# Sixteen-head attention: query and key rows laid out through a DRAM copy in place of placing products and masks

## The chip, the cores and the metric

One core of one Trainium2 chip. The metric is device time in microseconds (us) of one execution. The kernel before has a median of 1054.1 us over 3 runs (1053.83 to 1055.47).

## The reference, cut to what matters

The input is x, 8 batches of 512 tokens with 128 columns. Four blocks follow each other, each added to x: attention over chunks of 32 keys, a feed-forward with 8 experts of which each token takes 2, attention with 16 heads of 8 columns, and the same feed-forward again. The change is in the third block:

```python
qkv = jnp.einsum('nsd,ed->nse', x, qkv_w) + qkv_b
qkv = qkv.reshape(N, S, H, 3, hd).transpose(3, 0, 2, 1, 4)   # H = 16, hd = 8
q, k, v = qkv[0] * hm, qkv[1] * hm, qkv[2] * hm
energy = jnp.einsum('nhqd,nhkd->nhqk', q, k)
attention = jax.nn.softmax(energy / jnp.sqrt(jnp.float32(hd)), axis=-1)
out = jnp.einsum('nhqk,nhkd->nhqd', attention, v)
```

All of it is float32.

## The kernel before

The program has four stages, in the order of time: chunk attention of all batches with the routing for the first feed-forward (0 to about 196 us), the first feed-forward (to 328 us), the heads (328 to 876 us), the second feed-forward and the stores. Every engine has a stream of its own, written out by hand, and they meet at semaphores. SyncE (SP) issues the plain transfers, GpSimd (POOL) the indirect ones: scatters of routed rows (`scatter`, L1118) and gathers of expert results (`gathered`, L1135).

The heads run batch by batch (`heads_batch`), each as 16 steps, every step in two halves; a place in a batch is written (step, half). The 16 heads fall into 4 groups g of 4 heads hh, and the 512 tokens into 4 tiles t; a step is one pair (g, t). Per step TensorE (PE) does, in this order:

- 4 scores (`score`, L1538), 128 queries by 512 keys, which serve only to find the row maxima. They run LEAD = 6 steps ahead, into 3 banks of PSUM in turn. VectorE (DVE) reduces each to a column of maxima (`maxima`, L681).
- 4 products of keys with queries (`keys`, L1558), whose exponentials ScalarE (ACT) takes (`exponentials`, L970).
- the products with the values of the step before (`values`, L1570).
- one piece of side work at fixed places, all of it through the one bank 7. Before each piece `side_free` waits until whoever read the last one is done.

To keep float32 precision in a faster format, q and k are split into a high part (`qh`, `kh`, by ACT) and a low part (`ql`, `kl`, by POOL in `split`, L1201 and L1203). The operands of score and keys hold three copies of the 8 columns of each head, 32 rows to a head: high, high, low for queries (`qp`), high, low, high for keys (`kp`), and rows ONE and ONE + 1 for the maxima. `kp` holds one version of the group for each head hh, with the rows of the other three heads at zero. Both lie in `room`, which the chunk stage and the first feed-forward use for `shifted`, `expd`, `place`, `gel`, `prod`, `acts` and `yrow`.

How `qp` and `kp` are filled for group g of the next batch: `place_rows` (L1528, L1529) multiplies a 0/1 matrix `placer` with the high and the low part, two products for the queries (part 0) and two for the keys (part 1), into bank 7. ACT copies the one to `qp` and the other, with the ones added, to `krow` (L959), in `placed`. POOL's `placed` multiplies `krow` with 4 masks into `kp` (L1209, 4 operations), and then scales the values of the group into `va` (L1216). Groups 0 and 1 are placed at (7, 0) to (9, 1), group 2 at (12, 0) and (12, 1), all for the next batch, and group 3 at (0, 0) and (0, 1) for the present one (`LATE`). PE waits for the operands in `group_placed`, LEAD steps ahead of the group's first step: group 0 of the next batch at step 10, group 1 at step 14, groups 2 and 3 at steps 2 and 6 of the next batch.

For the next batch PE also does, at fixed places (`prepare_at`): the transposes of the normalised rows at (3, 1), which ACT copies to `xt_in`; the products for q at (4, 1) and k at (5, 1); the values at (6, 0). `max_rows` (L1545, L1547) turns the maxima into rows at (2, 1), (6, 1), (10, 1) and (14, 1). For the batch before (`finish_at`): `to_rows` at (1, 0), transposes at (3, 0), the output product at (4, 0), the routing from (10, 0) on. In batches 0 to 4 DVE adds expert results at (7, 0) to (8, 1) (`combine`, L485).

At the start SP loads x of the first two batches, the feed-forward weights `wgate` and `wdown`, the matrix `place` (L271), and then alternates fills of the DRAM buffer `xs` (2 MB each, L275) with the loads of the later batches. DVE takes the statistics of batch 2 inside its work on batch 0 (`input_statistics`, L350).

Of the kernel before, what the change touches and what calls it, by code (L numbers as in the profile page):

```python
# [20 lines left out]
B = 8  # L21
# [45 lines left out]
def build(nc, d, out):  # L67
    with ExitStack() as ctx:
# [31 lines left out]
        placer = sb("placer", [P, 4, G, P], F32R)  # L100
# [57 lines left out]
        with (nc.sbuf_tensor("shifted", [P, T, S], F32) as shifted, nc.sbuf_tensor("expd", [P, T, S], F32) as expd,  # L158
              nc.sbuf_tensor("place", [P, 4, G, P], F32) as place, nc.sbuf_tensor("gel", [P, 2, 2, HID], F32) as gel,
              nc.sbuf_tensor("prod", [P, 2, 2, HID], F32) as prod, nc.sbuf_tensor("acts", [P, 2, S], F32) as acts,  # L160
              nc.sbuf_tensor("yrow", [P, 2, T, P], F32) as yrow):
            pass
        room = sb("room", [P, 5 * T, S], F32R)
        attn = sb("attn", [P, T, CHUNK])
# [17 lines left out]
        krow = sb("krow", [P, S], F32R)  # L182
# [12 lines left out]
        names = """x_loaded early_loaded w_loaded place_loaded placer_ready ffw_loaded consts_ready passed stat_in stat_ff mv_in mv_ff var_in var_ff rstd_in rstd_ff top_ready pool_link half_ready rs_ready rws_ready wh_ready wl_ready wd_ready zeros_ready filled_0 filled_1 filled_2 filled_3 filled_rest  # L195
# [6 lines left out]
            bnormed bxt_ps bxt_ready bqkv_ps qv_ready qh_ready ql_ready va_ready krow_ready kp_ready qp_ps qp_ready  # L202
# [48 lines left out]
        def _(sp):  # L251
# [19 lines left out]
            sp.dma_start(place[:, :, :, :], d["place"]).then_inc(m["place_loaded"], 16)  # L271
# [19 lines left out]

            def row_of(q, k):
                group, j = ff_group(q)
                return sp.value_load(table[0:1, group, 0, j + k:j + k + 1])

            def rows_in(q):

                group, j = ff_group(q)
                if j == 0:
# [5 lines left out]
                    if group == 0:  # L305
                        sp.wait_ge(m["filled_3"], 16)
                        sp.wait_ge(m["filled_rest"], 16 * 8)
# [18 lines left out]
            for f in range(2):  # L326
# [16 lines left out]
        def _(dve):  # L343
# [392 lines left out]
            def prepare_at(b, at):  # L736
# [8 lines left out]
                if at == (6, 0):  # L745
# [16 lines left out]
            def ahead_beside(s):  # L762
# [11 lines left out]
                if s == 37:  # L774
                    prepare_at(0, (6, 0))
# [30 lines left out]
        def _(act_e):  # L806
# [105 lines left out]
            act_e.wait_ge(m["place_loaded"], 16)  # L912
            copy(placer[:, :, :, :], place[:, :, :, :]).then_inc(m["placer_ready"], 1)
# [843 lines left out]
```

## Time and profile before

The profiled execution took 1053.06 us, of which the span from the first to the last instruction is 1051.3 us.

| | before |
|---|---|
| median of 3 runs | 1054.1 us (1053.83 to 1055.47) |
| the profiled execution | 1053.06 us |
| its span | 1051.3 us |
| mean granted TensorE clock | 0.931 |
| busy: PE, DVE, ACT, POOL | 911.4, 719.4, 620.4, 567.2 us |
| moved by DMA | 69.90 MB |

A matmul's busy time overlaps that of its neighbours, so what an operation on PE costs is read from start to start of successive instructions, not from its duration. PEld is the loading of weights. A bracket in a timeline row tells how long the engine was idle before the row and what ended that. Times in brackets after an engine's name in the text are positions in the span.

### The profile page before, as it was taken

How to read it: one execution, taken by the hardware profiler on the slowest of the kernel's cores; microseconds unless marked ns; L12 is line 12 of the kernel's file. 1: busy time of each engine (PE TensorE's matmuls, PEld its weight loads, DVE VectorE, ACT ScalarE, POOL GpSimd, SP SyncE). 2: the span in 40 equal slices, each digit the busy share in tenths (PEclk: the TensorE clock that was granted, in tenths of full speed). 3: DMA queues.
4: the chain of work that ended last, by engine and by line, in shares of the span. 5: the costliest groups of instructions: out<-in, count | busy, mean ns of one | idle time of the engine just before them, and what ended most of it. 6: DMA issues, size and time to landing. Idle time of an engine off the chain costs nothing.

```text
span 1051.3 us, 16796 instructions
## 1 busy us (share of the span) xinstructions
PE 911.4 (87%) x4978; PEld 602.6 (57%) x4978; DVE 719.4 (68%) x1808; ACT 620.4 (59%) x1329; POOL 567.2 (54%) x679
## 2 busy tenths in 40 slices
PE   4687766798998999999899998899999998999960
PEld 2345444687886555555555555455555545888850
DVE  3788987456456887877787877876867754654642
ACT  4677654463453677767666676666766775544420
POOL 1557767372555557557668577266374412125565
PEclk9878876799998999999999999999999999999985
DMA  8990001243431000000000000001000001334442
GB/s 312 403 342 33 19 16 39 62 125 89 128 94 31 11 11 21 1 13 26 4 21 21 3 27 13 1 18 33 1 21 1 21 1 45 85 104 125 125 140 73
DMA packets 76150, 69.90 MB, mean 66 GB/s; under 512 B 8864, under 2 KB 61472, under 8 KB 75680
## 3 DMA queue, kind: packets, MB, share of 16 engines
q1 hardware_dynamic: 67008, 51.44, 15.1%
q0 software_dynamic: 8192, 16.79, 5.3%
q8 instruction: 45, 0.74, 0.3%
q10 hardware_dynamic: 864, 0.60, 0.2%
q14 instruction: 41, 0.34, 0.1%
HBM read 26.86 MB, written 41.94 MB: 65 GB/s over the span
## 4 chain that ended last, share of the span: by engine, by line
PE 60%; DVE 16%; POOL 12%; issue 5%; ACT 3%; DMA 2%; SPq 1%; POOLq 0%; DVEq 0%; ACTq 0%
PE banks L1538 9%; PE banks L1570 9%; PE banks L1558 8%; PE banks L1484 7%; POOL xs L1118 4%; PE banks L1458 4%; PE banks L1460 3%; PE banks L1459 3%; PE banks L1470 3%; PE banks L1272 3%; DMA res<-in_x 2%; POOL room L1209 2%; DVE mpad_odd L681 2%; DVE res L485 2%; PE banks L1528 2%
## 5 line engine op out<-in xcount | busy, mean ns | idle before, releaser
L970 ACT ACTIVATE wstage<-banks 128x512 f32<-128x512 f32 x512 | 276.3, 600 | 122.5 <-PE banks L1558 121.5
L1538 PE MATMUL banks<-room 128*128 128x512 f32 x512 | 224.7, 445 | 10.5 <-DVE mpad_odd L681 8.1
L1558 PE MATMUL banks<-qpm,room 128*128 128x512 f32 x512 | 202.6, 399 | 1.3 <-ACT wstage L970 1.2
L1209 POOL TENSOR_TENSOR room<-krow,cols 128x512 fp32r<-128x512 f32 x128 | 129.8, 1046 | 118.5 <-ACT krow L959 118.5
L681 DVE TENSOR_REDUCE mpad_even<-banks 128x1 fp32r<-128x512 f32 x256 | 163.7, 683 | 39.3 <-PE banks L1538 37.9
L681 DVE TENSOR_REDUCE mpad_odd<-banks 128x1 fp32r<-128x512 f32 x256 | 163.4, 683 | 34.7 <-PE banks L1538 32.8
L1135 POOL DMA_INDIRECT ybuf<-ys,yslots x128 | 122.0, 953 | 97.7 <-DMA ys<-yrow 48.4
L1538 PEld LDWEIGHTS banks<-room 128*128 128x128 f32 x512 | 99.3, 194 | 71.2 <-DVE mpad_odd L681 35.5
L1570 PE MATMUL banks<-wstage 128*32 128x512 f32 x1024 | 138.1, 612 | 2.0 <-issue 2.0
L1118 POOL DMA_INDIRECT xs<-xn_ff,slots x96 | 93.9, 978 | 68.7 <-issue 51.2
L649 DVE TENSOR_TENSOR prod<-banks,gel 128x512 f32<-128x512 f32 x84 | 57.8, 689 | 94.0 <-ACT gel L932 93.9
L1558 PEld LDWEIGHTS banks<-qpm,room 128*128 128x128 f32 x512 | 97.2, 191 | 22.7 <-ACT wstage L970 8.3
L932 ACT ACTIVATE gel<-banks 128x512 f32<-128x512 f32 x84 | 50.2, 597 | 97.2 <-PE banks L1460 97.1
L1484 PE MATMUL banks<-wd,acts 128*128 x672 | 88.9, 275 | 0.4 <-DVE yrow L656 0.2
L1484 PEld LDWEIGHTS banks<-wd,acts 128*128 128x128 f32 x672 | 81.6, 192 | 1.2 <-issue 1.1
L1458 PE MATMUL banks<-wh,xh 128*128 x168 | 74.2, 442 | 0.0
L485 DVE SCALAR_TENSOR_TENSOR res<-ybuf,wtok,res 128x128 f32<-128x128 f32 x128 | 50.4, 441 | 24.1 <-DMA ybuf<-ys,yslots 24.0
L1459 PE MATMUL banks<-wh,xl 128*128 x168 | 66.6, 396 | 0.0
L1460 PE MATMUL banks<-wl,xh 128*128 x168 | 66.5, 396 | 0.0
L1064 POOL TENSOR_TENSOR rstd_in<-mv_in,consts 128x4 f32<-128x4 f32 x16 | 3.2, 199 | 98.7 <-DVE mv_in L357 98.7
L1470 PE MATMUL banks<-ident,prod 128*128 128x128 f32 x336 | 50.7, 273 | 4.9 <-DVE prod L649 3.1
L848 ACT ACTIVATE expd<-banks,nmax 128x32 f32<-128x32 f32 x256 | 47.4, 342 | 12.2 <-DVE nmax L516 12.2
(185 smaller groups left out, 1548.0 us busy)
## 6 DMA issues: line engine op xcount, KB each, us to landing
xs<-yrow SPq DMA_DIRECT2D x9, 2048.0 KB, 13.9
xin<-xs SPq DMA_DIRECT2D x168, 64.0 KB
ys<-yrow SPq DMA_DIRECT2D x42, 256.0 KB, 2.3
res<-in_x SPq DMA_DIRECT2D x8, 256.0 KB, 5.8
wstage<-in_wgate SPq DMA_DIRECT2D x1, 2048.0 KB, 10.0
ybuf<-ys,yslots POOLq DMA_INDIRECT x128
out<-res SPq DMA_DIRECT2D x8, 256.0 KB, 3.2
xs<-yrow SPq DMA_DIRECT2D x3, 512.0 KB, 9.3
```

Of the source, the lines that this page charges most:

```text
L681: dve.tensor_reduce(mpad[group % 2][:, at % T, hh, ONE:ONE + 1], scored[:, :], AX.X, ALU.max, negate=True).then_inc(m["sc_max"], 1)
L970: act_e.activation(eb[:, n % EBUFS, h * S:(h + 1) * S], bank[KEY_BANKS[key % 3]][:, :], ACT.Exp, scale=SCALE_B).then_inc(m["st_exp"], 1)
L1118: pool.indirect_dma_start(xs, bass.IndirectOffsetOnAxis(ap=slots[:, col:col + 1], axis=0), routed_rows(n)[:, t, :], None).then_inc(m[f"sca ...
L1135: pool.indirect_dma_start(ybuf[:, n % 2, t * 2 + c, :], None, ys[k], bass.IndirectOffsetOnAxis(ap=yslots[:, col:col + 1], axis=0)).then_in ...
L1209: pool.tensor_tensor(kp[:, hh, g, :], krow[:, :], cols[:, 6 + hh:7 + hh].to_broadcast([P, S]), ALU.mult).then_inc(m["kp_ready"], 1)
L1458: pe.matmul(to, high, w_high, start=True, stop=False)
L1459: pe.matmul(to, low, w_high, start=False, stop=False)
L1460: last = pe.matmul(to, high, w_low, start=False, stop=True)
L1484: last = pe.matmul(to, acts[:, p % 2, (2 * k + c) * P:(2 * k + c + 1) * P], w, start=c == 0, stop=c == 1)
L1538: pe.matmul(bank[SCORE_BANKS[n % 3]][:, :], qp[:, g, t * P:(t + 1) * P], kp[:, hh, g, :], start=True, stop=True).then_inc(m["sc_ps"], 1)
L1558: pe.matmul(bank[KEY_BANKS[n % 3]][:, :], kp[:, hh, g, t * P:(t + 1) * P], qpm[:, g % 2, :], start=True, stop=True).then_inc(m["st_ps"], 1)
L1570: last = pe.matmul(bank[6][32 * hh:32 * hh + 32, :], va[:, t, g * GH + hh, :], eb[:, n % EBUFS, (hh % 2) * S:(hh % 2 + 1) * S], start=t == ...
```

## The change

- `place_rows`, `placer`, `krow`, the two ACT copies in `placed` and the masks of POOL's `placed` are gone, at all places. So are the load of `place` and its conversion by ACT.
- Two DRAM buffers hold the layout: `qd`, 4 groups of 128 rows by 512, and `kd`, 4 groups of 128 rows by 4 heads by 512. At the start, after the fills of `xs`, SP copies the ones and zeros of `kone` (a new input, 1 MB) into each group of `kd`, and zeros into `qd`.
- For every batch and group SP issues 6 copies of 32 rows by 512 (64 KB) from `qh`, `ql`, `kh`, `kl` into those buffers (`heads_out`). Before group 0 it waits for both high and both low parts.
- POOL then loads `qp` of a group with one transfer of 256 KB (`queries_in`) and `kp` with one of 1 MB (`keys_in`). The values are scaled as before (`values_placed`).
- `split` stands ahead of `finish_normalised` on POOL. ACT's copies to `qh` and `kh` wait for the copies out of the batch before.
- `prepare_at` moves: the transposes from (3, 1) to (2, 1), q and k to (3, 1) and (4, 1), the values to (5, 1), the copy to `qh` to (4, 0) and to `kh` to (5, 0).
- `gel` and `prod` leave `room` and have a place of their own.

```diff
-PLACED = {(7, 0): (0, 0), (7, 1): (0, 1), (8, 1): (1, 0), (9, 1): (1, 1), (12, 0): (2, 0), (12, 1): (2, 1)}
-LATE = ((0, 0), (0, 1))
-EARLY_PLACED = {38: (7, 0), 39: (7, 1), 40: (8, 1), 41: (9, 1)}
+COPIES = 6
...
+        def key_copy(g, c):
+            pitch = 32 * GH * S + S
+            rows_of = kd[g * P * GH * S:g * P * GH * S + GH * pitch].rearrange("(h x) -> h x", x=pitch)
+            return rows_of[:, 0:32 * GH * S].rearrange("h (r x) -> h r x", x=GH * S)[:, c * HD:(c + 1) * HD, 0:S]
+        def query_copy(g, c):
+            return query_rows(g).rearrange("(h r) s -> h r s", r=32)[:, c * HD:(c + 1) * HD, :]
...
-            sp.dma_start(place[:, :, :, :], d["place"]).then_inc(m["place_loaded"], 16)
...
+            for g in range(G):
+                sp.dma_start(key_rows(g), d["kone"]).then_inc(m["placed_cleared"], 16)
+                sp.dma_start(query_rows(g), zeros).then_inc(m["placed_cleared"], 16)
+            def heads_out(b, g):
+                of_group = slice(g * 32, (g + 1) * 32)
+                if g == 0:
+                    sp.wait_ge(m["qh_ready"], 2 * b + 2)
+                    sp.wait_ge(m["ql_ready"], 2 * b + 2)
+                if b:
+                    sp.wait_ge(m[f"q_in_{g}"], 16 * b)
+                    sp.wait_ge(m[f"k_in_{g}"], 16 * b)
+                for c, part in enumerate((qh, qh, ql)):
+                    sp.dma_start(query_copy(g, c), part[of_group, :].bitcast(F32)).then_inc(m[f"placed_{g}"], 16)
+                for c, part in enumerate((kh, kl, kh)):
+                    sp.dma_start(key_copy(g, c), part[of_group, :].bitcast(F32)).then_inc(m[f"placed_{g}"], 16)
...
+                if f == 0:
+                    for g in range(G):
+                        heads_out(0, g)
                 rows_out(q1 - 2)
                 rows_out(q1 - 1)
+                if f == 0:
+                    for b in range(1, B):
+                        for g in range(G):
+                            heads_out(b, g)
...
-            copy(placer[:, :, :, :], place[:, :, :, :]).then_inc(m["placer_ready"], 1)
...
-                    copy(qp[:, g, :], bank[7][:, :]).then_inc(m["qp_ready"], 1)
...
-                    act_e.activation(krow[:, :], bank[7][:, :], ACT.Identity, bias=cols[:, 6 + GH:7 + GH]).then_inc(m["krow_ready"], 1)
...
-                pool.wait_ge(m["krow_ready"], b * G + g + 1)
-                for hh in range(GH):
-                    pool.tensor_tensor(kp[:, hh, g, :], krow[:, :], cols[:, 6 + hh:7 + hh].to_broadcast([P, S]), ALU.mult).then_inc(m["kp_ready"], 1)
...
+            def queries_in(b, g):
+                if b:
+                    pool.wait_ge(m["qpm_ps"], (b - 1) * G + g + 1)
...
+                pool.wait_ge(m[f"placed_{g}"], 16 * COPIES * (b + 1))
+                pool.dma_start(qp[:, g, :], query_rows(g)).then_inc(m[f"q_in_{g}"], 16)
+            def keys_in(b, g):
+                if b:
+                    pool.wait_ge(m["st_ps"], ((b - 1) * STEPS + (g + 1) * T) * GH)
...
+                pool.wait_ge(m[f"placed_{g}"], 16 * COPIES * (b + 1))
+                pool.dma_start(kp[:, :, g, :], key_rows(g)).then_inc(m[f"k_in_{g}"], 16)
...
             def heads_batch(i, finish, prepare):
+                keys_in(i, G - 1)
                 if prepare:
                     heads_normalised(i + 1)
-                placed(i, G - 1)
+                values_placed(i, G - 1)
...
+                if prepare:
+                    split(i + 1)
                 if finish:
                     finish_normalised(i - 1)
                 if prepare:
-                    split(i + 1)
-                    placed(i + 1, 0)
-                    placed(i + 1, 1)
-                if prepare:
-                    placed(i + 1, 2)
+                    values_placed(i + 1, 0)
+                    queries_in(i + 1, 0)
+                    keys_in(i + 1, 0)
+                    queries_in(i + 1, 1)
+                    queries_in(i + 1, 2)
+                    keys_in(i + 1, 1)
+                    values_placed(i + 1, 1)
+                    queries_in(i + 1, 3)
+                    keys_in(i + 1, 2)
+                    values_placed(i + 1, 2)
...
-                pe.wait_ge(m["qp_ready"], b * G + g + 1)
-                pe.wait_ge(m["kp_ready"], (b * G + g + 1) * GH)
+                b, g = b + g // G, g % G
+                pe.wait_ge(m[f"q_in_{g}"], 16 * (b + 1))
+                pe.wait_ge(m[f"k_in_{g}"], 16 * (b + 1))
...
             def prepare_at(b, at):
-                if at == (3, 1):
+                if at == (2, 1):
                     side_free()
                     pe.wait_ge(m["bnormed"], b + 1)
                     transposes(bank[7], xn["in"]).then_inc(m["bxt_ps"], 1)
                     side_used("bxt_ready", b + 1)
```

## Rows read from the trace of the kernel before

**Rows 1.** The page: busy time by engine, and the chain by engine

```profile
PE 911.4 (87%) x4978; PEld 602.6 (57%) x4978; DVE 719.4 (68%) x1808; ACT 620.4 (59%) x1329; POOL 567.2 (54%) x679
...
PE 60%; DVE 16%; POOL 12%; issue 5%; ACT 3%; DMA 2%; SPq 1%; POOLq 0%; DVEq 0%; ACTq 0%
```

**Rows 2.** Busy time of one steady batch: PE, PEld, DVE, ACT, POOL, clock, DMA share, GB/s

```profile
540.10:608.30 68.20, 64.14 (x355) 36.74 (x354) 53.07 (x125) 46.71 (x89) 45.43 (x51) 1.00 0.05 16
```

**Rows 3.** Groups by line: first products of the query placings on PE, masks on POOL

```profile
L1528 PE MATMUL banks<-qh,placer 128*128 128x512 f32 x32 | 15.1, 471 | 11.9 <-POOL ql L1201 11.9
...
L1209 POOL TENSOR_TENSOR room<-krow,cols 128x512 fp32r<-128x512 f32 x128 | 129.8, 1046 | 118.5 <-ACT krow L959 118.5
```

**Rows 4.** Waits of PE: us in total, times, longest us

```profile
PE banks L1528 <- POOL ql L1201: 11.9, 5, 2.4
```

**Rows 5.** Timeline of PE, batch 3 steps 7 and 8, batch 4 step 7

```profile
573.83 0.47 PE L1528 MATMUL banks<-qh,placer 128*128 128x512 f32 x1 [2.43 <-POOL ql L1201]
...
574.38 0.40 PE L1538 MATMUL banks<-room 128*128 128x512 f32 x1
...
578.86 0.39 PE L1528 MATMUL banks<-qh,placer 128*128 128x512 f32 x1
...
579.31 0.39 PE L1538 MATMUL banks<-room 128*128 128x512 f32 x1
...
642.05 0.47 PE L1528 MATMUL banks<-qh,placer 128*128 128x512 f32 x1 [2.42 <-POOL ql L1201]
```

**Rows 6.** Timeline of PE, batch 5 step 0, batch 6 step 7

```profile
682.70 0.80 PE L1538 MATMUL banks<-room 128*128 128x512 f32 x1 [3.11 <-DVE mpad_odd L681]
...
783.04 0.47 PE L1528 MATMUL banks<-qh,placer 128*128 128x512 f32 x1 [2.27 <-POOL ql L1201]
...
783.82 0.63 PE L1558 MATMUL banks<-qpm,room 128*128 128x512 f32 x1
```

**Rows 7.** Timeline, batch 3, around (2, 1) and (3, 1): POOL, PE, ACT

```profile
550.14 1.04 POOL L1100 TENSOR_TENSOR xn_in<-xn_in,rstd_in 128x512 f32<-128x512 f32 x1
...
550.72 0.39 PE L1545 MATMUL banks<-room,identr 128*128 128x512 f32 x1
...
554.84 0.60 PE L1272 MATMUL banks<-ident,xn_in 128*128 128x128 f32 x4
...
555.60 0.60 ACT L813 ACTIVATE xt_in<-banks 128x512 f32<-128x512 f32 x1
```

**Rows 8.** Timeline of DVE, batch 3, steps 7 to 10

```profile
574.81 1.29 DVE L681 TENSOR_REDUCE mpad_odd<-banks 128x1 fp32r<-128x512 f32 x2 [2.24 <-PE banks L1538]
...
587.23 1.29 DVE L681 TENSOR_REDUCE mpad_even<-banks 128x1 fp32r<-128x512 f32 x2 [1.16 <-PE banks L1538]
```

**Rows 9.** Timeline of POOL, then of PE at (10, 1), batch 3

```profile
562.21 0.97 POOL L1118 DMA_INDIRECT xs<-xn_ff,slots  x1 [0.31 <-issue]
...
573.65 1.28 POOL L1203 TENSOR_TENSOR kl<-kt,kh 128x512 fp32r<-128x512 f32 x1
...
587.73 0.41 PE L1545 MATMUL banks<-room,identr 128*128 128x512 f32 x1
```

**Rows 10.** Timelines of POOL, SP and PE where the feed-forward hands over to the heads

```profile
315.17 1.28 POOL L1203 TENSOR_TENSOR kl<-kt,kh 128x512 fp32r<-128x512 f32 x1 [2.74 <-ACT kh L813]
...
317.09 0.36 SPq L317 DMA_DIRECT2D ys<-yrow  x1
...
328.76 0.94 PE L1538 MATMUL banks<-room 128*128 128x512 f32 x3 [1.57 <-POOL room L1209]
```

**Rows 11.** DMA issues: count, KB each, median us from issue to landing

```profile
ys<-yrow SPq DMA_DIRECT2D x42, 256.0 KB, 2.3
...
wstage<-in_wdown SPq DMA_DIRECT2D x1, 1024.0 KB, 11.9
place<-in_place SPq DMA_DIRECT2D x1, 1024.0 KB, 13.9
```

**Rows 12.** Timeline of DVE, chunk attention of batch 0

```profile
27.99 0.87 DVE L350 BATCH_NORM_STATS2 stat_in<-res 128x6 f32<-128x128 f32 x4 [5.78 <-DMA res<-in_x]
```

More of the change, by code:

```diff
@@ L948, in feed_forward @@
                     beside(s)
-            def placed(b, g, part):
-                act_e.wait_ge(m["qp_ps"], b * 2 * G + 2 * g + part + 1)
-                if part == 0:
-                    copy(qp[:, g, :], bank[7][:, :]).then_inc(m["qp_ready"], 1)
-                else:
-                    if not (at_first(b) and g == 0):
-                        act_e.wait_ge(m["kp_ready"], (b * G + g) * GH)
-                    act_e.activation(krow[:, :], bank[7][:, :], ACT.Identity, bias=cols[:, 6 + GH:7 + GH]).then_inc(m["krow_ready"], 1)
             def exponentials(i, s, pair):
@@ L1000, in prepare_at @@
                                      scale=cols[:, 4:5]).then_inc(m["qv_ready"], 1)
+                if at == (4, 0):
+                    act_e.wait_ge(m["qv_ready"], b * 2 + 1)
+                    if b:
+                        for g in range(G):
+                            act_e.wait_ge(m[f"placed_{g}"], 16 * COPIES * b)
+                    copy(qh[:, :], qv[:, :]).then_inc(m["qh_ready"], 1)
                 if at == (5, 0):
-                    act_e.wait_ge(m["qv_ready"], b * 2 + 1)
-                    copy(qh[:, :], qv[:, :]).then_inc(m["qh_ready"], 1)
-                if at == (6, 0):
                     act_e.wait_ge(m["qv_ready"], b * 2 + 2)
+                    if b:
+                        for g in range(G):
+                            act_e.wait_ge(m[f"placed_{g}"], 16 * COPIES * b)
                     copy(kh[:, :], kv[:, :]).then_inc(m["qh_ready"], 1)
-                if at in PLACED:
-                    placed(b, *PLACED[at])
             def heads_batch(i, finish, prepare):
@@ L1017, in heads_batch @@
                         finish_at(i - 1, at)
-                    if at in LATE:
-                        placed(i, G - 1, half)
                     if prepare:
@@ L1248, in _ @@
             split(0)
-            placed(0, 0)
-            placed(0, 1)
-            pool.wait_ge(m["acts_ps"], 2 * FF_QUADS[0][1])
-            placed(0, 2)
-            pool.wait_ge(*stored_rows(FF_QUADS[0][1] - 2))
-            pool.wait_ge(*stored_rows(FF_QUADS[0][1] - 1))
+            for g in range(G - 1):
+                queries_in(0, g)
+                keys_in(0, g)
+            queries_in(0, G - 1)
+            for g in range(G - 1):
+                values_placed(0, g)
             heads_batch(0, False, True)
@@ L1619, in prepare_at @@
             def prepare_at(b, at):
[L1620 removed]
+                if at == (2, 1):
                     side_free()
@@ L1656, in heads_batch @@
                         finish_at(i - 1, at)
-                    if at in LATE:
-                        place_rows(i, G - 1, half)
                     if prepare:
@@ L1704 @@
 _INS = ("x", "wq", "wk", "wv", "wo", "wqb", "wkb", "wvb", "wfc", "cols", "rows", "rw", "pes", "wgate", "wdown",
-        "ident", "own", "iota", "place", "count", "grid")
+        "ident", "own", "iota", "kone", "count", "grid")
 def kernel(L0_attn_a_x, L0_attn_a_Wq, L0_attn_a_bq, L0_attn_a_Wk, L0_attn_a_bk, L0_attn_a_Wv, L0_attn_a_bv, L0_attn_a_Wo,
@@ L1723 @@
     of_head = [p // 32 == h for h in range(GH)]
-    place = np.zeros((P, 4, G, P), np.float32)
-    for part, copies in enumerate(((0, 1), (2,), (0, 2), (1,))):
-        for c in copies:
-            for h in range(H):
-                for j in range(HD):
-                    place[h * HD + j, part, h // GH, h % GH * 32 + c * HD + j] = 1
+    kone = np.broadcast_to(np.stack([one_rows & h for h in of_head], 1)[:, :, None], (P, GH, S)).astype(np.float32)
     count = np.stack([p[:, None] < p[None, :], np.ones((P, P), bool)], 1)
```

71 lines of the change are left out of this document (33 added, 38 removed).

## The prediction

> **What bounds the kernel now.** I read the page first. PE is busy 87% of the span and carries 60% of the chain of waits, POOL 12% though it is busy half the time [rows 1]: so POOL sits on the path somewhere, by order rather than by load. Next the busy times of one steady batch of the heads. Of 68.2 us PE is busy 64.1 at full clock, DVE 53.1, ACT 46.7, POOL 45.4, and the DMA engines 5% [rows 2]. There PE is the bound, and what is taken from its stream comes off the time, as long as DVE (15 us below) and ACT keep up. That batch repeats: the placing at (7, 0) of batch 3 starts at 573.83 and that of batch 4 at 642.05, 68.2 us later [rows 5]. The 4 us that PE idles have one main cause in the list of waits: the placing of the queries waits for `ql` from POOL, 5 times, 11.9 us in all [rows 4]. Those are batches 2 to 6, 2.3 to 2.4 us each [rows 5, 6]. POOL is late there because `split` stands behind eight scatters and `finish_normalised`.
>
> **The placings leave PE.** There are 32 of queries [rows 3] and as many of keys, 64 pairs of products. From the start of a pair to the start of the next score takes 0.55 us at (7, 0) (573.83 to 574.38) and 0.45 at (8, 1) (578.86 to 579.31) [rows 5]; I take 0.5. Six pairs belong to the first batch and run before the heads, where other things decide (below). Batches 0 to 6 have 8 pairs each and batch 7 has 2, 58 pairs, 29.0 us, all on the path. With them goes the wait for `ql`: 11.9 us. PE then has no reader of `ql` at all; it meets the copies only at step 10. One wait of 2.27 us, in batch 6, was followed by products of 0.63 us where they take 0.40, the lower of the clock's two levels (1.2 GHz in place of 2.4) [rows 6]; at some 0.2 us more per product and seven products behind it that is 1.3 us, which should go too. Bounds 0 and 1.7.
>
> **What DVE keeps.** In batches 0 to 4 DVE adds expert results in steps 7 and 8 and is busy almost without a break until its idle 1.16 us before 587.23; the 2.24 us before 574.81 are PE's wait for `ql` passed on [rows 8]. When that wait and four pairs (2.0 us) go from PE, DVE has only the 2.24 us and the values' addition (0.6 us, moved half a step ahead) to give: 2.8 against 4.4. Scores may run 3 banks ahead, 1.2 us more than now, so 0.4 us per batch stays behind, 2.0 in all. In batch 5 PE waits 3.11 us for DVE in step 0 [rows 6], which is at the block table; the pair at (0, 0) lies ahead of that wait and its 0.5 us goes into it. Sum: 2.5 us lost, bounds 0 and 10 (DVE decides in all of steps 7 to 10, 2 us for each of five batches).
>
> **A new wait at (2, 1).** The transposes of the next batch's rows move to (2, 1), right ahead of `max_rows` in the same bank. Two things follow. `xn_in` is ready at 551.18 (550.14 + 1.04), while PE reaches `max_rows`, the same place, at 550.72 [rows 7]: 0.5 us too late, with the last signal 0.55. Both sides hang on `to_rows` at (1, 0), so removing the pairs at (0, 0) and (0, 1) moves them together; POOL's new `keys_in` ahead of the normalisation is one issue, in time in which POOL is idle. Then `max_rows` must wait until ACT has copied the transposes out. At (3, 1) that copy ends at 556.20 (555.60 + 0.60), 1.36 us after the transposes' start at 554.84, of which PE itself needs 0.4 [rows 7]: 0.95 us of idle. Together 1.5 us in each of batches 0 to 6, 10.5 us. Queued behind are the scores and keys of step 3, so DVE and ACT wait as well, and nothing fills the hole. Bounds: 0 (if ACT and POOL run ahead), and 3 us per batch (if ACT still has two exponentials to do, 0.55 each, before the copy).
>
> **The transfers.** SP issues 24 copies of 64 KB per batch at 0.36 to 0.4 us each [rows 10], some 10 us of a queue that has nothing else to do in the heads; 1.5 MB out and 5 MB in per batch against a DMA share of 5% [rows 2]. POOL loses 16 masks of 1.046 us per batch [rows 3] and gains 8 transfers. Only indirect ones are in the trace, 0.97 us with 0.31 before it [rows 9]; I take 1.3 each, 10.4 against 16.8 us. The cost of a 1 MB load isn't shown by any row of its own. From below: 256 KB land after 2.3 us. From above: 13.9 us, with 3 MB queued ahead. `place` (1 MB) was issued 0.4 us behind `wdown` (1 MB) and landed 13.9 against 11.9 us after its issue: 2.4 us per MB [rows 11]. I take 2.4 + 2.3 = 4.7 us.
>
> Is a group there when PE asks? `kl` ends at 574.93 today [rows 9]. Ahead of it go `finish_normalised` (some 5.3 us; its two large operations are like the one of 1.04 [rows 7]) and 4 masks (4.2 us [rows 3]): about 565.4. Six copies: 2.4 + 2.3 us, 570.1. POOL is then done with `finish_normalised` and the values at 571.2, issues two loads until 573.8, and the keys are in at 578.5. PE asks at the start of step 10, which is 3.2 us ahead of the 587.73 of (10, 1) [rows 9], 584.5; less 3.5 us that it is now earlier (1.0 for (0, 0) and (0, 1), 2.4 + 1.6 in steps 7 to 9, less 1.5), 581. Margin 2.5 us. The other groups ask later by 4 steps each and their buffers come free in between; each has over 5 us. So I cost the loads at nothing in the batches, with 1 us of lateness costing 7.
>
> Here a rule of the Trainium skill bears. "DMA: Bandwidth & Descriptors", section "Why a DMA increments its semaphore by 16 and not by 1", says that a transfer issued from SP is spread over as many engines, up to 16, as divide the slowest dimension of both sides. For the copies (32 on one side, 4 heads on the other) that would be 4 engines. No row here shows such a transfer; as an estimate from the page it makes the six copies some 1.4 us longer, which the margin just holds in the batches and which would put the hand-over below at 2.3 us in place of 0.9.
>
> **From the feed-forward to the heads.** Here the chain is new. `kl` ends at 316.45; SP's rows of the 18th quad are out at 317.45 and `heads_out` follows; PE's first score started at 328.76, after the masks [rows 10]. Now: 317.45 + 2.4 + 2.3 = 322.2, two issues 2.6, the load 4.7: 329.5, with the signal 329.7. That is 0.9 us later. PE's earlier end (four pairs, 2 us) is hidden by this wait. The scores that follow go at DVE's pace, so the two pairs among them are worth nothing.
>
> **The start.** DVE waits 5.78 us for x of batch 2 [rows 12], whose transfer lies behind `place` and a fill. Without `place` it lands 2.4 us earlier [rows 11], and DVE's work on batch 0 moves up by as much: 2.4 us gained, bounds 0 and 2.5. ACT's conversion of `place` ran while ACT had nothing to do. The filling of `kd` and `qd` comes behind all loads of x and has 100 us until the first feed-forward.
>
> **Sum.** 29.0 + 11.9 + 1.3 - 2.5 - 10.5 - 0.9 + 2.4 = 30.7 us. The profiled execution took 1053.06, so 1022.4; its time lies 1 us below the median of the runs, within their spread. I forecast 1022 us, with 1014 to 1030 from the small bounds.
>
> **Rivals.** (a) DVE takes over: it decides in steps 7 to 10 of five batches, 7.5 us less gained, 1030 us; for it speaks that it idles only 3.4 us there, against it that PE was almost never held by it. (b) No new wait at (2, 1), because POOL and ACT get ahead: 10.5 us more, 1012 us; against it speaks that both are driven by PE's own stream. (c) The new holes bring the clock down as the one in batch 6 did: waits of 2.4 us did so once in five, so seven times 1.7 to 3.4 us would be 1034 to 1046 us; but each new hole is 1.5 us and cut in two by the transposes. (d) The other side: the keys of group 0 come late at step 10. If a 1 MB load behaves like the 13.9 us of [rows 11], it is 9.2 us slower than I take, 6.7 beyond the margin, in 7 batches 47 us, and 9 at the hand-over: over 1070 us. It decides from 7.2 us for a load, and makes the kernel slower than before from about 11.2. Against it: those 13.9 us were queue, and the engines are idle here. A page would make it worse: the Trainium skill, "SBUF — State Buffer", section "SBUF: two separate sides", has transfers issued from GpSimd held up while VectorE runs in a mode that takes the shared port, since GpSimd can't write their descriptors. The indirect ones take 0.97 us beside a DVE that is busy 78% of the batch, so here no such hold shows. A mild form, 1 to 3 us late, gives 1029 to 1043. (e) PE's stream is not what decides and the time stays: hardly, as PE's waits in a batch sum to 4 us.
>
> **Chances.** Forecast 0.57, (a) 0.12, (b) 0.09, (c) 0.06, (d) mild 0.09, (d) to the point of slower 0.05, (e) 0.02. The range of 1011 to 1038 holds the forecast, (a), (b) and the nearer parts of (c) and mild (d). 0.2% is about what a measurement of this kernel tells from no change: faster 0.93, same 0.02, slower 0.05.
>
> **What would show it.** In the changed kernel's profile: a steady batch of some 63 us; no L1528 in the waits of PE; a wait of PE at (2, 1) for `xn_in` of about 0.5 us and one for the ACT copy of about 0.9, 7 times each; no wait of PE for a load in the heads; POOL's busy time down by 50 us; DVE's wait for x of batch 2 at 3.4 us. The forecast is wrong if the product behind `group_placed` waits for a DMA in each batch, if the granted clock falls in the heads, or if DVE ends PE's waits in steps 7 to 10 by more than a microsecond.

## The result and the profile after

| | before | after |
|---|---|---|
| median | 1054.6 us (1053.83 to 1055.47) | 1040.0 us (1036.79 to 1041.82) |
| profiled execution, span | 1053.06, 1051.3 us | 1039.73, 1037.9 us |
| rows of the 18th quad ready (copied out on SP) | 317.1 | 319.3 |
| first score | 328.8 | 335.7 |
| first and last product of keys | 345.9, 874.1 | 352.8, 860.1 |

The ratio is 0.9859, 95% interval 0.9841 to 0.9878: 14.6 us faster, where I had forecast 32 and no less than 16. The last three rows of the table are positions in the span, from the timelines. They split the 13.4 us that the span lost: the stages up to the 18th quad (a block of 512 feed-forward rows) +2.2, from there to the first keys (28.8 before, 33.5 after) +4.7, the heads from first to last keys (528.2, then 507.3) -20.9, the rest +0.6. The sum of my prediction put against this: -2.4, +0.9, -29.2, 0.

The page of the kernel after, busy time by engine, and the chain by engine (before: [rows 1]):

```profile
PE 891.3 (86%) x4850; PEld 583.0 (56%) x4850; DVE 704.7 (68%) x1808; ACT 586.0 (56%) x1264; POOL 475.0 (46%) x615
...
PE 63%; DVE 20%; issue 5%; POOL 4%; ACT 3%; DMA 3%; SPq 1%; POOLq 0%; DVEq 0%; ACTq 0%
```

POOL has lost 92 us of work and fell from 12% of the chain to 4%; DVE rose from 16% to 20%. One steady batch (stretch, busy PE, PEld, DVE, ACT, POOL, clock, DMA share, GB/s; before: [rows 2]):

```profile
541.50:605.90 64.40, 61.33 (x339) 33.89 (x338) 50.40 (x125) 42.84 (x81) 33.85 (x43) 1.00 0.37 123
```

It takes 64.4 us in place of 68.2, where I had expected some 63, and the DMA engines are busy 37% of it in place of 5%. The list of PE's waits (us in total, times, longest) is the view that tells most (before: [rows 4]):

```profile
PE banks L1580 <- issue: 8.1, 7, 1.6
PE banks L1580 <- DMA room<-kd: 7.8, 1, 7.8
...
PE banks L1587 <- ACT xt_in L852: 4.8, 7, 0.7
...
PE banks L1322 <- POOL xn_in L1124: 2.8, 7, 0.4
```

L1580 is the score, L1587 `max_rows`, L1322 the transposes. The wait for `ql` is gone. The wait at (2, 1) is there, 7 times, in two halves as forecast, 7.6 us of idle in all where I had 10.5 for the loss of time (e6 below measures that one). Not forecast are the first two: 7 waits of a score, one per batch, and 7.8 us at the hand-over. PE's timeline in batch 3 shows one of the seven, and below it the wait at (2, 1) (start, duration, idle before and its end):

```profile
581.05 0.40 PE L1600 MATMUL banks<-qpm,room 128*128 128x512 f32 x1
582.28 0.47 PE L1580 MATMUL banks<-room 128*128 128x512 f32 x1 [0.84 <-issue]
```
```profile
551.93 0.63 PE L1322 MATMUL banks<-ident,xn_in 128*128 128x128 f32 x4 [0.43 <-POOL xn_in L1124]
553.25 0.50 PE L1587 MATMUL banks<-room,identr 128*128 128x512 f32 x1 [0.69 <-ACT xt_in L852]
```

The score at 582.28 is the first of step 10, the place of `group_placed` for group 0. "issue" names no engine; what came just before is the landing of the keys. POOL's timeline, then SP's, at the same place:

```profile
565.81 1.29 POOL L1227 TENSOR_TENSOR kl<-kt,kh 128x512 fp32r<-128x512 f32 x1 [0.87 <-ACT kh L852]
...
572.39 0.46 POOL L1236 TENSOR_TENSOR wstage<-v,rows 128x128 f32<-128x128 f32 x1
573.53 0.66 POOL L1247 DMA_DIRECT2D room<-qd  x1 [0.68 <-DMA kd<-kh]
574.30 0.55 POOL L1260 DMA_DIRECT2D room<-kd  x1
```
```profile
567.17 1.21 SPq L319 DMA_DIRECT2D qd<-qh  x2
568.42 0.58 SPq L319 DMA_DIRECT2D qd<-ql  x1
569.04 0.58 SPq L321 DMA_DIRECT2D kd<-kh  x1
569.67 0.58 SPq L321 DMA_DIRECT2D kd<-kl  x1
570.29 0.58 SPq L321 DMA_DIRECT2D kd<-kh  x1
570.98 1.21 SPq L319 DMA_DIRECT2D qd<-qh  x2
```

Read it as a chain: `kl` done at 567.10; six copies, one per 0.63 us, the last issued at 570.29; POOL starts the loads at 573.53 and issues that of the keys at 574.30. How long such a load takes stands in the DMA list of a stretch (KB each, us from issue to landing): around 574.3, around 327.0 (hand-over), and around 541.9 (group 3, which has no transfer beside it):

```profile
room<-kd POOLq DMA_DIRECT2D x1, 1024.0 KB, 7.9
```
```profile
room<-kd POOLq DMA_DIRECT2D x1, 1024.0 KB, 8.6
```
```profile
room<-kd POOLq DMA_DIRECT2D x1, 1024.0 KB, 5.1
```

574.30 + 7.9 = 582.2, and the score starts at 582.28. By itself a load costs 5.1 us, near my 4.7; in the place that matters it takes 7.7 to 8.6, in all eight batches. The last line of SP's rows shows what is beside it: right behind group 0 go the 18 copies of the other groups, until 582.7.

The hand-over (before: [rows 10]), SP, POOL, PE:

```profile
319.27 0.36 SPq L349 DMA_DIRECT2D ys<-yrow  x1
319.73 1.40 SPq L319 DMA_DIRECT2D qd<-qh  x2
...
323.05 0.58 SPq L321 DMA_DIRECT2D kd<-kh  x1
```
```profile
326.40 0.60 POOL L1247 DMA_DIRECT2D room<-qd  x1 [7.76 <-DMA kd<-kh]
327.00 0.57 POOL L1260 DMA_DIRECT2D room<-kd  x1
```
```profile
335.70 1.62 PE L1580 MATMUL banks<-room 128*128 128x512 f32 x3 [7.82 <-DMA room<-kd]
```

From 319.63, where SP is free, to the first score are 16.1 us; my steps gave 12.2 (2.4 + 2.3 + 2.6 + 4.7 + 0.2). The copies took 6.8 and not 4.7, the two issues on POOL 0.6 up to the keys' and not 2.6, the load 8.6 and not 4.7. At the start DVE's wait for x of batch 2 is 3.42 us, as forecast from [rows 12]:

```profile
26.42 0.88 DVE L389 BATCH_NORM_STATS2 stat_in<-res 128x6 f32<-128x128 f32 x4 [3.42 <-DMA res<-in_x]
```

### The profile page after: what moved, and what is told of

It reads as the page before. It is cut to its first block, busy times and chain, and to the rows that moved or that the text cites. A ratio compares the mean times of both kernels' runs of the same rounds, so it can differ in the third digit from the quotient of the medians.

```text
span 1037.9 us, 16641 instructions
## 1 busy us (share of the span) xinstructions
PE 891.3 (86%) x4850; PEld 583.0 (56%) x4850; DVE 704.7 (68%) x1808; ACT 586.0 (56%) x1264; POOL 475.0 (46%) x615
## 4 chain that ended last, share of the span: by engine, by line
PE 63%; DVE 20%; issue 5%; POOL 4%; ACT 3%; DMA 3%; SPq 1%; POOLq 0%; DVEq 0%; ACTq 0%
PE banks L1580 10%; PE banks L1612 10%; PE banks L1600 8%; PE banks L1534 7%; PE banks L1322 4%; PE banks L1508 3%; PE banks L1520 3%; PE banks L1509 3%; PE banks L1510 3%; DVE mpad_even L720 3%; DVE mpad_odd L720 3%; PE banks L1328 2%; DMA res<-in_x 2%; POOL ybuf L1159 2%; DVE tsum L569 2%
## 5 line engine op out<-in xcount | busy, mean ns | idle before, releaser
L996 ACT ACTIVATE wstage<-banks 128x512 f32<-128x512 f32 x512 | 273.4, 598 | 141.3 <-PE banks L1600 139.2
L1580 PE MATMUL banks<-room 128*128 128x512 f32 x512 | 230.1, 458 | 23.1 <-issue 8.1
L1580 PEld LDWEIGHTS banks<-room 128*128 128x128 f32 x512 | 99.5, 195 | 112.7 <-DVE mpad_odd L720 45.5
L1247 POOL DMA_DIRECT2D room<-qd x32 | 18.2, 569 | 135.7 <-DMA kd<-kh 122.8
L524 DVE SCALAR_TENSOR_TENSOR res<-ybuf,wtok,res 128x128 f32<-128x128 f32 x128 | 37.9, 344 | 25.0 <-DMA ybuf<-ys,yslots 24.8
L852 ACT ACTIVATE acts<-banks 128x512 f32<-128x512 f32 x84 | 49.8, 593 | 7.5 <-PE banks L1520 7.5
## 6 DMA issues: line engine op xcount, KB each, us to landing
xs<-yrow SPq DMA_DIRECT2D x9, 2048.0 KB, 14.6
```

Source lines behind the costliest of these rows:

```text
L996: act_e.activation(eb[:, n % EBUFS, h * S:(h + 1) * S], bank[KEY_BANKS[key % 3]][:, :], ACT.Exp, scale=SCALE_B).then_inc(m["st_exp"], 1)
L1580: pe.matmul(bank[SCORE_BANKS[n % 3]][:, :], qp[:, g, t * P:(t + 1) * P], kp[:, hh, g, :], start=True, stop=True).then_inc(m["sc_ps"], 1)
```

## The experiments

Two theories. **A, the load against its own copies:** the 1 MB load of the keys is slow because the copies of the groups behind it, and its own size, meet in the DMA queues; it is then late at step 10 (8.1 us) and at the hand-over. **B, the placings were worth less:** DVE or POOL sets the batch once PE has less to do, and the waits for loads merely show where PE stands. Besides, each term of my sum was to be measured alone.

**e1: the copies of the other groups held back** (on the changed kernel, on SP).

```diff
+                if g == 1:
+                    sp.wait_ge(m["k_in_0"], 16 * (b + 1))
```

> The changed kernel with one wait more: SyncE issues the copies out of groups 1 to 3 of a batch only when the 1 MB key load of group 0 has landed. In the changed kernel that load takes 7.9 us in batch 3 (574.30 to 582.19) and 8.6 at the hand-over, while the one of group 3, with nothing beside it, takes 5.1 (541.87 to 547.01). Theory A (the load is slow because 18 copies of 64 KB run beside it): it takes 5.1 to 5.6 us, PE's idle ahead of step 10 (8.1 us in 7 batches) falls below 2 us, the first score comes 3 us earlier, and the whole is 9 to 11 us faster than the changed kernel, 1029 to 1031. Theory B (a load issued from GpSimd is slow by itself behind the query load): it stays at 7.5 to 8 us and the time at 1038 to 1041. Groups 1 to 3 come some 5 us later, group 1 is wanted 14 us after group 0, so neither theory has PE wait for them.

1047.8 us, ratio 0.9929 (0.9903 to 0.9955), slower than the changed kernel. But the load of group 0, now without copies beside it, took 5.1 to 5.7 us in six of eight batches (7.0 and 7.3 in the other two) in place of 7.7 to 8.6, and the first score came 13.0 us after the 18th quad's rows, not 16.4. The DMA list of e1 around 322.9, the load at the hand-over:

```profile
room<-kd POOLq DMA_DIRECT2D x1, 1024.0 KB, 5.2
```

So the contention is the change's own: some 2.5 us of the load. Which engines it concerns can be read from the changed kernel. This is the stretch in which only the six copies of group 0 run (last two numbers: DMA share, GB/s):

```profile
568.50:572.50 4.00, 4.00 (x26) 2.36 (x29) 3.32 (x7) 2.96 (x6) 3.69 (x7) 1.00 0.26 94
```

A share of 0.26 is 4.2 of the 16 DMA engines. The trace also has a record of each write to a semaphore that closes a part of a transfer. By these every copy ends in four parts, one copy per 0.65 us, so copies issued every 0.63 us keep four engines full. The load ends in 16 parts. In the seven loads of group 0 that fall within the heads, 12 parts are done 4.5 to 5.7 us after the issue (all 16 of the load at 541.87, which is alone: 4.4 to 4.8), and only the last four take 6.4 to 8.0. So what is late is a quarter of the load, and the number fits the four engines of the copies; that they are the same four is inferred, not shown. The gain was more than lost again because groups 1 to 3 then came late, which neither theory had allowed for: PE's waits at the score sum to 13.3 us in the heads (8.1 in the changed kernel), and its busy time there is 10.2 us longer at a mean clock of 0.97 in place of 0.99. Here is e1 in batch 3, where PE asks for group 1 at step 14:

```profile
602.50 0.77 PE L1582 MATMUL banks<-room 128*128 128x512 f32 x1 [3.17 <-issue]
```

That product runs at the lower of the two clocks (0.77 us, against 0.47 above).

**e2: small loads for the keys.** The zeros of `kp` don't change; from batch 1 on only the 24 rows of each head are loaded, 4 x 48 KB in place of 1 MB.

```diff
-                pool.dma_start(kp[:, :, g, :], key_rows(g)).then_inc(m[f"k_in_{g}"], 16)
+                    for hh in range(GH):
+                        own_rows = slice(hh * 32, hh * 32 + 24)
+                        pool.dma_start(kp[own_rows, hh, g, :], rows_of[own_rows, hh, :]).then_inc(m[f"k_in_{g}"], 16)
```

> The changed kernel, but from batch 1 on a key load brings only the rows that differ from the batch before: 4 transfers of 24 rows by 512 (48 KB each) in place of one of 1 MB. Zeros and ones stay in SBUF from batch 0. If the size of the load is what makes PE idle ahead of step 10 (8.1 us in 7 batches): the four land 4 to 5 us after the first issue, the idle falls below 1 us, and the heads take 7 to 8 us less than in the changed kernel, 1031 to 1033 in all; the hand-over to the heads is unchanged, since batch 0 still loads 1 MB. If the copies out or the query load hold PE up and not the key load, the idle stays at 6 us or more and the time at 1038 to 1041. Rival of cost: three more issues of 0.6 us per group on GpSimd, 7 us per batch, off the path.

1027.4 us, ratio 0.9765 (0.9734 to 0.9796). The waits for loads in the heads are gone but for one of 0.5 us, and the heads take 499.1 us: 29.1 less than before, where my sum without the start and the hand-over was 29.2. This is the run that decides: A holds in the heads, and B has no room there. (Such differences of single traces are good to 1 or 2 us: the same heads take 528.2 us in the kernel before and 529.1 in e10.)

**e3: only `split` ahead of `finish_normalised`,** in the kernel before; the placings stay.

```diff
+                if prepare:
+                    split(i + 1)
                 if finish:
                     finish_normalised(i - 1)
                 if prepare:
-                    split(i + 1)
```

> The kernel before, with one change of order on GpSimd: split of the next batch ahead of finish_normalised. It measures the wait for ql by itself. My sum: the 11.9 us of idle at L1528 go, with 1.3 us of low clock in batch 6, of which VectorE keeps 0.4 us in batches 2 to 4: 1042 to 1043. Rival (VectorE decides in steps 7 to 10 of batches 2 to 4): 4 to 6 us gained, 1048 to 1050.

1039.5 us, ratio 0.9862 (0.9842 to 0.9881): two lines moved in the old kernel bring as much as the whole change. The heads are 13.8 us shorter; I had 11.9 + 1.3 for wait and clock. DVE kept 0.5 us in each of batches 2 to 4 (step 9), and a shorter time at the lower clock in batch 5 gave 1.2 us back, so that the match is partly luck.

**e4: one product in place of two in each placing** (kernel before).

```diff
-                pe.matmul(bank[7][:, :], placer[:, 2 * part, g, :], hi[:, :], start=True, stop=False)
-                pe.matmul(bank[7][:, :], placer[:, 2 * part + 1, g, :], lo[:, :], start=False, stop=True).then_inc(m["qp_ps"], 1)
+                pe.matmul(bank[7][:, :], placer[:, 2 * part, g, :], hi[:, :], start=True, stop=True).then_inc(m["qp_ps"], 1)
```

> The kernel before with the second product of every placing left out (the low parts don't get into the operands), so 64 products of 0.23 us less on PE, 58 of them in the heads; nothing else changes, ACT copies and masks included. If PE's stream is the bound, as I summed it, 13.3 us are gained less some 1 us that VectorE keeps: 1041 to 1043. If VectorE or the waits for the readers of bank 7 take over, 4 to 8 us are gained: 1046 to 1050.

1043.4 us, ratio 0.9908 (0.9873 to 0.9943); the heads 8.4 us shorter, not 12. In steps with two placings PE gains the full 0.2 us a product (step 0: 4.0 to 3.6 us from keys to keys), but the wait for `ql` stays at 11.7 us, and behind it the clock now fell in batches 3 and 4 (in the kernel before only in batch 6), which gave some back. So a placing's product is priced rightly where nothing else waits.

**e5: the high parts copied early** (changed kernel, whole loads): the four copies of group 0 that need only `qh` and `kh` go before SP waits for the low parts.

```diff
+                for rows_of, c, part, name, n in ((query_copy, 0, qh, "qh_ready", 1), (query_copy, 1, qh, None, 0), (key_copy, 0, kh, "qh_ready", 2),
+                                                  (key_copy, 2, kh, None, 0), (query_copy, 2, ql, "ql_ready", 1), (key_copy, 1, kl, "ql_ready", 2)):
+                    if g == 0 and name:
+                        sp.wait_ge(m[name], 2 * b + n)
```

> The changed kernel, but SP issues the four copies of a group that need only the high parts as soon as those are there, and the two of the low parts when these come; all loads stay whole (1 MB for the keys). Theory A: what PE waits for at step 10 (8.1 us in 7 batches, up to 1.3 us each) is the chain low parts, six copies at 0.63 us, load; four of the copies leave it, 2.5 us, more than the largest wait, so the wait goes and with it what followed it: heads 8 us shorter than the changed kernel's 507.3, about 1032 us. In the hand-over nothing or little, since there the yrow copies on SP come last. Theory B: the load takes 7.9 us because it runs against the copies of the groups behind it; with the copies earlier it still meets them, takes as long, and a wait of 0 to 1 us stays: 1035 to 1040 us.

1031.4 us, ratio 0.9798 (0.9772 to 0.9824); the heads 500.9 us, 6.4 less than in the changed kernel, and PE's "issue" waits fell from 8.1 to 2.4 us. The loads of group 0 still take 7.5 to 8.7 us, as the rival expected, so both halves were right: the load stays slow, and starting the chain earlier hides it. It starts less than 2.5 us earlier, since POOL, which issues the load, is now the later one (no idle before it; before, it had waited 0.68 us for the copies):

```profile
564.51 0.46 POOL L1234 TENSOR_TENSOR wstage<-v,rows 128x128 f32<-128x128 f32 x1
564.91 0.66 POOL L1245 DMA_DIRECT2D room<-qd  x1
565.57 0.57 POOL L1258 DMA_DIRECT2D room<-kd  x1
```

**e6: the first `max_rows` ahead of the transposes** (on e2), on PE and on ACT.

```diff
-                    if at in ((2, 1), (6, 1), (10, 1)):
+                    if at in ((2, 0), (6, 1), (10, 1)):
```

> The kernel with four diagonal loads of 24 rows per group (e2), with the first max_rows moved from (2, 1) to (2, 0), ahead of the transposes instead of right behind them in the same bank. Theory A: PE's wait for ACT's copy to xt_in (4.8 us, 7 times) has no reader in its way any more and goes, the wait for xn_in (0.4 us) stays or grows by the time that max_rows takes: 0.95 x 7 = 6.6 us less than e2's 1027.4 by the prediction's size of that wait, 4.8 less by the measured one: about 1021 to 1023 us. Theory B: the step is then set by DVE (its maxima for the row come half a step earlier), and PE waits for them in place of the copy: no gain, 1027 us.

1020.3 us, ratio 0.9689 (0.9664 to 0.9715), 7.1 us below e2; the heads 491.6, 7.5 less. Step 2 takes 4.6 us from keys to keys in place of 6.1 or 6.2. Both halves of the wait are gone from PE's list, the one for `xn_in` too, since `max_rows` now fills the time in which POOL finishes. The wait at (2, 1) itself cost more than the 7.5 us: step 2 is 1.57 us shorter in each of batches 1 to 6 and 1.9 in batch 0, 11.3 in all. That is more than the 7.6 us of idle in PE's list, since a product that must wait also loses the overlap with its neighbour: `max_rows` can't start before the transposes' 0.63 us are over and copied out, where in e6 the product behind them starts 0.35 us after their own start. The other 3.9 us were lost again elsewhere, most of it in three places: 2.1 in step 9, behind which PE, now earlier, meets the loads of group 0 once more (4 waits, 2.2 us, against one of 0.5 in e2), 1.1 in the first step of the heads and 1.0 in step 1 of batch 5, where more of e6 than of e2 ran at the lower clock.

**e7: the constants of `kp` loaded before the hand-over** (on e2). GpSimd loads zeros and ones of groups 0 to 2 during the feed-forward; batch 0 then needs only the small loads.

```diff
+            for g in range(G - 1):
+                pool.dma_start(kp[:, :, g, :], d["kone"]).then_inc(m["k_once"], 16)
```

> The kernel with four diagonal loads of 24 rows per group (e2), but in the first batch too: GpSimd loads the zeros and ones of groups 0 to 2 of kp straight from the constant input during the first feed-forward, and batch 0 then needs only the diagonals. The theory that the hand-over costs 4 to 5 us because of the 1 MB load (8.6 us, against 4 to 5 us for a small one): time from the 18th yrow copy to the first score falls from about 16 to about 12 or 13 us, 3 to 4 us less than e2: about 1024 us. Rival: the hand-over is set by the six copies at 0.63 us and their landing, and by the issue of the loads on GpSimd: the score comes at most 1 us earlier, 1026 to 1027 us.

1031.0 us, ratio 0.9774 (0.9743 to 0.9806): no gain on e2. In its trace the first score comes 14.2 us after the 18th quad's rows (e2: 15.7), the first keys 31.3 (32.4): 1.1 us, nearer the rival. The DMA list of e7 around 329 shows why: even 48 KB take 3.3 us there (median of four; the last 4.9), with the copies of the other groups beside them, and four issues on POOL take the place of one.

```profile
room<-kd POOLq DMA_DIRECT2D x4, 48.0 KB, 3.3
```

The rest of e7 lies in the early stages, which scatter (below).

**e8: e5, e6 and e7 together, with the small loads.**

> The three edits together (e5 with diagonal loads, e6, e7) on the changed kernel: if they add up, 4.8 to 6.6 us for the order at (2, 1), 3 to 4 us at the hand-over, nothing more for the early high parts in the batches (no load is late there any more): 1016 to 1020 us, the heads at 493 us. If DVE has become the bound of steps 7 to 10 and of step 0 once PE's waits are gone, they add up to less: 1021 to 1025 us, with PE's waits for mpad growing beyond 5 us.

1016.7 us, ratio 0.9649 (0.9615 to 0.9682), the fastest version here: 37.6 us below before, with heads of 488.6 us. PE's waits for `mpad` have not grown (6.0 us in the heads, as in e2), so DVE hasn't become the bound of the heads. e8's list of PE's waits there begins with:

```profile
PE banks L1350 <- DVE abd L727: 4.7, 7, 0.7
PE banks L1588 <- DVE mpad_odd L718: 3.7, 2, 3.6
PE banks L1588 <- DVE mpad_even L718: 2.3, 6, 0.6
```

**e9: the preparation back at its old places** (changed kernel, whole loads).

```diff
-                if at == (2, 1):
+                if at == (3, 1):
...
-                if at in ((3, 1), (4, 1)):
-                    n = at[0] - 3
+                if at in ((4, 1), (5, 1)):
+                    n = at[0] - 4
...
-                if at == (5, 1):
+                if at == (6, 0):
```

> The changed kernel (whole loads) with the preparation of the next batch back at its old places: transposes at (3, 1), q and k at (4, 1) and (5, 1), the values at (6, 0), the copies to qh and kh where they were. Theory: two things follow and pull against each other. The wait at (2, 1) goes, 7.5 us by the difference between the heads of e2 and e6. But the low parts come one step later, 4.3 us, and with them the loads of group 0, which are 0.8 to 1.3 us late already: PE would wait about 5 us at step 10 in 7 batches, 27 us more than the 8.1 us now, and the hand-over isn't touched: 1040 + 27 - 7.5 = 1058 to 1060 us, slower than the kernel before. Rival: the ends of finish_normalised and of the scatters on GpSimd set the loads, not the low parts: then the loads stay where they are and the kernel gains the 7.5 us, 1032 us.

1063.3 us, ratio 1.0100 (1.0080 to 1.0120): slower than the kernel before by 1%, as expected. The parts of the sum were not: PE waits 27.0 us for the loads, 7 times, which is 18.9 more than in the changed kernel and not 27 more. The rest is the clock, which falls behind the wait in six of the seven batches: PE's busy time in the heads is 11.4 us longer, at a mean clock of 0.97 in place of 0.99. In steps 2 to 6 of batches 1 to 6, where the wait at (2, 1) is gone, e9 gains 1.4 us each, near the 1.57 of e6. e9, PE in batch 3, then the busy times of the 3.4 us after it (clock 0.50, which is 1.2 GHz):

```profile
590.36 0.47 PE L1580 MATMUL banks<-room 128*128 128x512 f32 x1 [3.48 <-issue]
```
```profile
591.70:595.10 3.40, 3.40 (x15) 1.80 (x8) 0.94 (x2) 1.13 (x3) 0.06 (x1) 0.50 0.27 100
```

The outcome is that of my rival (d), slower than before, but with a cause beside the load's: with the load at 7.8 to 8.6 us and the low parts one step later, the change loses.

**e10: `place` loaded late** (kernel before, nothing else).

```diff
-            sp.dma_start(place[:, :, :, :], d["place"]).then_inc(m["place_loaded"], 16)
...
+            sp.dma_start(place[:, :, :, :], d["place"]).then_inc(m["place_loaded"], 16)
```

> The kernel before with one edit: the 1 MB matrix is loaded behind x of the batches 6 and 7 and not ahead of the fills; nothing else. It isolates the start. Theory of the prediction: x of batch 2 lands 2.4 us earlier, DVE's wait for it falls from 5.78 to about 3.4 us, batch 0 ends 2.4 us earlier and all that follows with it: ratio to the kernel before 0.9977, about 2.4 us. Rival: what comes at the end of the stage is set by PE and its clock, which take the time back: ratio within 0.9990 to 1.0010, with DVE's wait shorter all the same.

1050.9 us (12 runs), ratio 0.9969 (0.9952 to 0.9986): 3.3 us, between 1.5 and 5.1, which holds my 2.4. The mechanism came out smaller in the trace: DVE's wait is 4.35 us, not 3.4, and its work on batch 2 starts at 27.09 in place of 27.99 [rows 12], 0.9 us earlier. So the time agrees, but this trace does not show it to come from there.

## Why the prediction was wrong, point by point

| term | predicted | measured | by |
|---|---|---|---|
| wait for `ql`, and its clock | 13.2 | 13.8 | heads of before and e3 |
| placings less what DVE keeps | 26.5 | 26.6 | e2's 29.1, less 13.8, plus 11.3 |
| wait at (2, 1) | -10.5 | -11.3 | step 2 of e2 and e6 |
| loads late at step 10 | 0 | -8.2 | heads of the changed kernel and e2 |
| hand-over | -0.9 | -4.8 | both traces |
| start | 2.4 | 3.3 (1.5 to 5.1) | e10 |

The column of measured terms sums to 19.4 us, and the kernel gained 14.6. Most of the difference lies ahead of the 18th quad and is taken up under the start.

**The step that failed is "I cost the loads at nothing in the batches", with its "Margin 2.5 us".** I put 15.6 us between the end of `kl` and PE's question at step 10, and 13.1 us of chain into it. The trace has 14.3 (567.10 to 581.4) and 15.2 (to 582.28). The copies until POOL's first load took 6.4 us in place of the 5.8 that I had by POOL's own work; up to the keys' issue 7.2 in place of 8.4, as a plain load issues in 0.55 to 0.66 us and not 1.3; the load 7.9 in place of 4.7. PE asked 1.3 us sooner than I had, but a load of 4.7 us would still have been in time (7.2 + 4.7 = 11.9). The 1 MB term is the mis-sized one, and not as a price by itself (5.1): I took "the engines are idle here" from [rows 2], a trace in which the 24 copies did not exist. e1 shows that they cost the load some 2.5 us. My rival (d) was priced from 7.2 us on, the true size was 7.7 to 8.6, and its mild form, to which I gave 0.09, came true: 8.2 us in the heads.

**The hand-over** failed by the same term (+3.9) and by the copies (+2.1), less 2.0 for the cheaper issues on POOL: SP issues one in 0.58 us, every 0.63 us, where I took 0.4 from the plain copies [rows 10], 1.4 us in six. The last of them landed 2.4 us after its issue by the semaphore writes, near my 2.3, and POOL issued the load another 0.9 us later. The Trainium skill's "DMA: Bandwidth & Descriptors", section "Why a DMA increments its semaphore by 16 and not by 1", from which I had estimated copies 1.4 us longer, puts each of them on 4 engines. The trace agrees (share 0.26 of 16, four parts to a copy); as the four engines need 0.65 us for a copy and SP 0.63 for its issue, either limit alone would give about the 1.4 us. The other page that I weighed, the Trainium skill's "SBUF — State Buffer", section "SBUF: two separate sides", has transfers issued from GpSimd held up while VectorE runs in a mode that takes the shared port. No such hold shows here: loads issued on POOL take 0.55 us, and in e1 a load takes 5.1 us (379.86 to 384.96) while DVE is busy for 5.07 of the 5.10 us. Whether any of these operations of DVE runs in such a mode no run here shows.

**The heads otherwise** came out as summed, 29.1 against 29.2, and nearly term by term. A placing is worth its 0.5 us (two in step 0: 4.0 to 3.0 us from keys to keys), and the wait at (2, 1) its 1.5 us per batch: PE idles less than I had (0.69 and 0.43 us, not 0.95 and 0.55) but loses the overlap of its products besides (e6). What DVE keeps has the right size in the wrong place, and this is luck. Step 13, where I had nothing, takes 0.4 to 0.7 us longer in each of batches 1 to 6, 3.7 in all (e2 against before: 5.4 to 5.6 us, then 4.8 or 4.9). DVE is busy almost without a break through the routing there. PE's second score of the step starts 0.3 us late (594.46 in batch 3), where in the kernel before the pairs of group 2 in step 12 had filled the time; that this is the cause is read from the timelines and not tested. Step 9, where I had put the loss, is 1.1 us shorter in each of batches 0 to 3, and one placing is worth only 0.5 of that.

**The start** is the least certain term. DVE's wait in the changed kernel is 3.42 us as forecast, but that is in part because DVE came to it 0.8 us later: its work on batch 2 starts at 26.42 in place of 27.99, so that 1.6 us are gained there and not 2.4 (0.9 in e10). In the profiled execution of the changed kernel even that can't be seen at the 18th quad, which is 2.2 us later than before. Over the traces here its position runs from 313.7 to 321.1 us in the nine kernels without an early load of `place` (mean 316.8), and from 317.1 to 319.4 in the three with it (mean 318.4). It goes roughly with the clock that the chunk stage was granted: 0.80 up to 196 us in e2 (313.7) and e10 (315.7), 0.78 in the kernel before, 0.77 in the changed kernel (319.3) and e7 (321.1); e8 (0.79, 318.4) does not fit. So 4.6 us of the miss against the profiled execution (predicted 314.7, there 319.3) may be scatter of this kind. That is not shown: there is one trace per kernel, and all four runs of the changed kernel (1036.8 us and more) lie above the 1035.2 that the measured terms would give. The 8.3 us in the heads and the 3.9 at the hand-over are the change's own.

Of the signs that I named, these came: no wait for `ql`, the wait at (2, 1) 7 times, POOL's busy time down (92 us, not 50), DVE's wait of 3.4 us. Of the steady batch I had 63 us and the trace 64.4. "The forecast is wrong if the product behind `group_placed` waits for a DMA in each batch": it did.

## What to carry to other kernels

A transfer that a change adds must be priced beside the other transfers that the same change adds, and in the order in which they enter the queues; the idle engines of the old trace say nothing of that. Where only a small part of a block changes, load that part: four small loads took 8.2 us off the heads against one of 1 MB whose zeros never change. And try the parts singly: here half of what the sum promised lay in moving two lines on GpSimd (e3), and the order of two pieces of side work at one place (e6) was worth half as much again. And measure a local wait in its own step: the time of the whole mixes it with the clock and with what the gain uncovers (e6, e9).

## What the hardware showed that was not expected

A copy from 32 rows of SBUF into strided rows of DRAM takes SP 0.58 us to issue, against 0.36 for a plain one. A direct load issued on GpSimd takes 0.55 us, less than the 0.96 of an indirect one. A load of 1 MB takes 5.1 us alone and 7.7 to 8.6 us beside eighteen copies of 64 KB, though the DMA engines are busy only 37% of the batch: the copies keep about four of the sixteen engines full (share 0.26), and it is four of the load's sixteen parts that come late.

Waits of PE of 3.2 to 5.1 us in steady work were followed by 3.4 to 6.8 us at 1.2 GHz in six of seven cases (e9; the shortest was not). The seven waits of up to 1.6 us in the changed kernel's step 10 never were, but one of 1.42 us in e1 was, ahead of step 14 of batch 4 (its product at 670.12 took 0.77 us, and the clock of the next 3.4 us was 0.50). So the length of the wait alone does not tell.
